# Middle rounds of a graph propagation: four signal groups for the last batch's gathers, and TensorE's start before its add

### What does this kernel compute?

```python
def _L2_gnn_ref(x, edge_index):
    K, ALPHA = 16, 0.1
    ...
    norm = (deg_inv_sqrt[row] * deg_inv_sqrt[col])[:, None]
    h = x
    for _ in range(K):
        h_neighbors = jax.ops.segment_sum(norm * h[row], col, num_segments=N)
        h = (1.0 - ALPHA) * h_neighbors + ALPHA * x
    return h
```

### Which lines change?

The last batch's gathers signal three semaphores of their own beside the common one: columns 0 to 3 the common one, 4 and 5 together, 6, and 7. VectorE waits for each group as it comes to it. For the last column of the last batch VectorE updates S before F. TensorE issues start of batch b+1 ahead of add of batch b, in every batch; at the round's end the matmul into `p_end` comes ahead of the one into `pc`. ScalarE waits for the first values of the round before (`s_z`) at the start of a round.

```diff
--- before.py
+++ after.py
@@ -1912,10 +1912,11 @@
             s_v, s_ix, s_g, s_up, s_s, s_st, s_ss = (sem("r_vector"), sem("r_rows_set"), s_stream[2],
                                                      sem("r_summed"), sem("r_values"), sem("r_stored"), sem("r_sums"))
             s_c, s_h = quad("r_start_loaded"), quad("r_values_loaded")
-            s_end = [sem(f"r_last_gathered_{k}") for k in range(2)]
+            s_end = {j: sem(f"r_last_gathered_{j}") for j in (4, 6, 7)}
             s_pu, s_pv = sem("r_last_parts_summed"), sem("r_last_parts_scaled")
             LB = NB - 1
-            LEFT = 16 * len(s_end)
+            LEFT = 16 * (J - 4)
+            end_of = {4: 4, 5: 4, 6: 6, 7: 7}
             s_cr, s_z, s_zo, s_fv = (sem("r_carry"), sem("r_first_values"), sem("r_first_stored"),
                                      sem("r_vector_first"))
             MID = ROUNDS - 2
@@ -1939,17 +1940,23 @@
                     one(2 * q + 2, 0)
                 one(MID - 1, 1)
 
-            def sums_of(own, h, j, g, S, s_s):
+            def sums_of(own, h, j, g, S, s_s, value_first=False):
 
                 before = S[:, (h - 1) % 2, J - 1, :] if j == 0 else S[:, h % 2, j - 1, :]
-                own.add(V.scalar_tensor_tensor(out=F[:, 0:D], in0=g[:, j, :], scalar=scan_s[:, h, j, 1:2],
-                                               in1=F[:, 0:D], op0=ALU.mult, op1=ALU.add))
+
+                def first():
+                    own.add(V.scalar_tensor_tensor(out=F[:, 0:D], in0=g[:, j, :], scalar=scan_s[:, h, j, 1:2],
+                                                   in1=F[:, 0:D], op0=ALU.mult, op1=ALU.add))
+                if not value_first:
+                    first()
                 last = V.scalar_tensor_tensor(out=S[:, h % 2, j, :], in0=before, scalar=scan_s[:, h, j, 0:1],
                                               in1=g[:, j, :], op0=ALU.mult, op1=ALU.add)
                 if s_s is None:
                     own.add(last)
                 else:
                     last.then_inc(s_s, 1)
+                if value_first:
+                    first()
                 own.settle()
 
             with nc.Block() as block:
@@ -2005,7 +2012,7 @@
                                 return
                             G.sem_inc(s_turn_p)
                             for j in range(J):
-                                done = s_g[h] if j < J - 2 else s_end[j - J + 2]
+                                done = s_end[end_of[j]] if j in end_of else s_g[h]
                                 G.indirect_dma_start(out=g_[:, h % GB, j, :], out_offset=None, in_=y_t[odd],
                                                      in_offset=bass.IndirectOffsetOnAxis(ap=idx_s[:, h, j:j + 1], axis=0)
                                                      ).then_inc(done, 16)
@@ -2037,9 +2044,9 @@
                                 T.matmul(pu[h % 2][1][:, 0:3, :], ident[:], S[:, h % 2, 4:7, :], start=False, stop=True
                                          ).then_inc(s_pu, 1)
                                 after(pe, s_ss, r * NB + b + 1)
-                                T.matmul(pc[:], B[:], S[:, h % 2, J - 1, :], start=True, stop=True).then_inc(s_cr, 1)
                                 T.matmul(p_end[:], ident[:], S[:, h % 2, J - 1, :], start=False, stop=True
                                          ).then_inc(s_up, 1)
+                                T.matmul(pc[:], B[:], S[:, h % 2, J - 1, :], start=True, stop=True).then_inc(s_cr, 1)
                                 return
                             after(pe, s_ss, r * NB + b + 1)
                             for g in range(2):
@@ -2047,7 +2054,7 @@
                                                 start=False, stop=True)
                             last.then_inc(s_up, 1)
                         after(pe, s_s, r * NB)
-                        skewed(pe, (0, add), (-1, start))
+                        skewed(pe, (-1, start), (0, add))
                     rounds(pe, one)
 
                 @block.scalar
@@ -2075,6 +2082,7 @@
                                                     scale=k[:, j, 0:1])
                             last.then_inc(s_s, 1)
                         after(act, s_ss, r * NB)
+                        after(act, s_z, r)
                         skewed(act, (-2, slots), (1, value))
                     rounds(act, one)
 
@@ -2087,12 +2095,12 @@
                             own.base, own.n = r * per_round + b * per_batch, 0
                             after(dve, s_ix, 2 * (r * NB + b) + 2)
                             after(dve, s_up, r * NB + b - 1)
-                            ends = {J - 2: s_end[0], J - 1: s_end[1]} if is_last(b) else {}
-                            s_g.wait(dve, h, gathered(r, n + 1, h, 16 * len(ends)))
+                            ends = s_end if is_last(b) else {}
+                            s_g.wait(dve, h, gathered(r, n + 1, h, LEFT if ends else 0))
                             for j in range(J):
                                 if j in ends:
-                                    dve.wait_ge(ends[j], 16 * (r + 1))
-                                sums_of(own, h, j, g_[:, h % GB], S, None if j < J - 1 else s_ss)
+                                    dve.wait_ge(ends[j], 16 * list(end_of.values()).count(j) * (r + 1))
+                                sums_of(own, h, j, g_[:, h % GB], S, None if j < J - 1 else s_ss, is_last(b) and j == J - 1)
                             dve.wait_ge(s_ss, r * NB + b + 1)
                             assert own.n == per_batch
                             dve.sem_inc(s_turn_v)
```

### Where does the old version spend its time?

The page is one execution under the profiler, slowest core; times in us unless marked ns, Lnnn a source line. Parts: engine busy times, 40 slices in busy tenths (PEclk is TensorE's granted clock), DMA queues, the critical chain, the costliest instruction groups (busy, mean ns, idle before and its releaser), DMA issues. The chain is left out here.

```text
span 14306.0 us, 142166 instructions
## 1 busy us (share of the span) xinstructions
PE 7071.4 (49%) x21306; PEld 4355.3 (30%) x21306; DVE 6243.1 (44%) x24009; ACT 4511.6 (32%) x15400; POOL 8443.5 (59%) x8690
## 2 busy tenths in 40 slices
PE   3457576665644444444444444444444444466222
PEld 2345465444422222222222222222222222244110
DVE  4446795557743333333333333333333333365222
ACT  3457665566621111111111111111111111155222
POOL 4455564444556666656666666666666666655766
PEclk6565567776666666666666666666666666677555
DMA  5667774446744333333333333333333333355222
GB/s 170 210 194 213 225 267 155 144 138 209 228 140 129 94 98 95 96 95 95 95 99 94 95 96 98 97 94 95 96 97 94 96 96 96 105 160 165 64 61 59
DMA packets 970288, 1804.52 MB, mean 126 GB/s; under 512 B 412879, under 2 KB 423549, under 8 KB 970062
## 3 DMA queue, kind: packets, MB, share of 16 engines
q1 hardware_dynamic: 687725, 1384.14, 29.5%
q0 software_dynamic: 282336, 418.19, 13.6%
HBM read 1070.12 MB, written 738.89 MB: 126 GB/s over the span
## 5 line engine op out<-in xcount | busy, mean ns | idle before, releaser
L365 POOL DMA_INDIRECT r_g<-y_t,idx_s x5768 | 5517.2, 957 | 3531.7 <-issue 1940.0
L1945 DVE SCALAR_TENSOR_TENSOR F<-r_g,scan_s,F 128x96 f32<-128x96 f32 x5488 | 1758.3, 320 | 5402.6 <-DMA c_u<-in_L_gnn_ub 1471.0
L2074 ACT ACTIVATE H<-r_pu,kc_e 128x96 f32 (+1 forms) x5474 | 1345.7, 368 | 6960.0 <-DMA wts<-in_edge_weight 4300.5
L2046 PE MATMUL r_pu<-r_S,ident 128*128 128x384 f32 x2688 | 1503.7, 699 | 3099.7 <-remote 1881.1
L2028 PE MATMUL r_pu<-H,ident 128*128 (+2 forms) x2744 | 1540.6, 652 | 1371.2 <-ACT H L2074 1078.9
L2046 PEld LDWEIGHTS r_pu<-r_S,ident 128*128 128x128 f32 x2688 | 663.0, 264 | 3764.2 <-remote 2015.8
L1947 DVE SCALAR_TENSOR_TENSOR r_S<-r_S,scan_s,r_g 128x96 f32<-128x96 f32 x5488 | 1720.5, 314 | 0.5
L2029 PE MATMUL r_pu<-r_c,ident 128*128 128x384 f32 (+1 forms) x2744 | 1405.3, 601 | 0.0
L2028 PEld LDWEIGHTS r_pu<-H,ident 128*128 128x128 f32 x2744 | 664.3, 255 | 2106.5 <-issue 1898.5
L2029 PEld LDWEIGHTS r_pu<-r_c,ident 128*128 128x128 f32 x2744 | 675.8, 246 | 552.9 <-issue 343.8
L806 POOL DMA_INDIRECT kv_t<-seg_s,idx_s x392 | 398.1, 1016 | 349.1 <-ACT seg_s L863 231.3
(11 more groups left out here) (333 smaller groups left out, 12463.2 us busy)
## 6 DMA issues: line engine op xcount, KB each, us to landing
r_c<-c_t SPq DMA_DIRECT2D x686, 384.0 KB
y_t<-H SPq DMA_DIRECT2D x672, 384.0 KB
r_g<-y_t,idx_s POOLq DMA_INDIRECT x5880
kv_t<-n_kv SPq DMA_DIRECT2D x49, 776.0 KB
y_t<-d_yx SPq DMA_DIRECT2D x98, 384.0 KB
agg_t<-e_S SPq DMA_DIRECT2D x49, 416.0 KB
x1s_t<-e_xb SPq DMA_DIRECT2D x50, 384.0 KB
h_t<-e_h SPq DMA_DIRECT2D x50, 384.0 KB
```

The costliest lines, as they stand in the source:

```text
L365: G.indirect_dma_start(out=to(j), out_offset=None, in_=table, in_offset=bass.IndirectOffsetOnAxis(ap=idx_s[:, h, j:j + 1], axis=0)).then_i ...
L1945: own.add(V.scalar_tensor_tensor(out=F[:, 0:D], in0=g[:, j, :], scalar=scan_s[:, h, j, 1:2], in1=F[:, 0:D], op0=ALU.mult, op1=ALU.add))
L2046: last = T.matmul(pu[h % 2][g][:], ident[:], S[:, h % 2, 4 * g:4 * g + 4, :], start=False, stop=True)
L2074: last = A.activation(v[:, j, :], pu[h % 2][j // 4][:, j % 4, :], ACT.Copy, scale=k[:, j, 0:1])
```

### How fast was the old version?

| what | before |
|---|---|
| time, median of 3 | 14278.75 us |
| profiled execution: time, span | 14307.74 us, 14306.0 us |
| GpSimd (POOL) busy | 8443.5 us, 59% |
| TensorE (PE) busy | 7071.4 us, 49% |
| VectorE (DVE) busy | 6243.1 us, 44% |
| ScalarE (ACT) busy | 4511.6 us, 32% |
| gathers of the middle rounds, L365 | 957 ns of one |
| a round: last store of one (7048.36) to that of the next (7658.13) | 609.8 us |
| middle rounds, idle of POOL put down to scan_s L2060 | 1259.6 us, 145 times |

### Did it help?

The edit cost 1.5% of the run time.

The changed kernel takes 14481.85 us (median of 8 runs, 14453.2 to 14509.34), the kernel before on the same chip 14268.92 us (8 runs, 14240.95 to 14303.03). The ratio is 1.0149, 95% interval 1.0134 to 1.0164: 213 us slower, 15.2 us for each of the 14 middle rounds.

What follows compares the result with a forecast made beforehand. GpSimd's gathers set the pace inside rounds, TensorE's order counts at their ends: 18.9 us against 13.8, less small swaps, adds 4 to 4.5 us in each of 14 rounds, about 57 us, giving 14,335 us, range 14,235 to 14,410.

Steps and rivals of the forecast that it cites:

- The dependency: TensorE's order: value, start, add become one chain for each batch, since start(47) precedes add(46) and needs value(45).
- The place of the loss: Round ends: 4 to 4.5 us added per round, times 14, about 57 us; nothing added mid-round.
- The spare of 1.6 us: Mid-round: delayed value(4q) would free its rows at 7313.5, GpSimd wants them at 7315.1, so nothing is added.
- The miss: Mid-round: if the delayed value's rows came too late, 1 us lost in each of some 150 loop turns.
- The term for the ends: Round's end, ScalarE's resumption to last store: 18.9 us against 13.8, less small swaps, 4 to 4.5 us added.
- The chain's length: Round's end: values, starts and adds of batches 45 to 48 in sequence, with issue 0.4, take 18.9 us.
- The small parts: Signal groups and VectorE's order do nothing mid-round; at a round's end two swaps save 0.3 us or so each.
- all landed by then: Round's end: all eight gathers have landed when ScalarE and VectorE resume, so finer signals bring nothing forward.
- The other side: Round's end: add(46) passes before ScalarE's hold, start(48) off the path; 2.5 to 3 us saved per round, 14,240 us; faster 0.23.

### Why the prediction had the direction and not the size

**The cause, outright.** TensorE's order is the whole loss. For each batch TensorE first adds up the old values and the constant part in PSUM (the start), then the new sums (the add), and ScalarE turns the result into the batch's value. With the order put back and the rest of the change kept the kernel took 1.0003 times the time of the kernel before (0.9988 to 1.0018); with the order alone changed, 1.0133 times. Start of batch b+1 needs the value of batch b-1, whose PSUM tile it takes over. Put ahead of add of batch b, it makes that add wait for this value, and TensorE's signal that lets ScalarE make the value often comes late. GpSimd, whose gathers set the pace, then stops after three batches instead of four. With four PSUM tiles, so that no start needs a recent value, the new order took 0.9961 times the time of before, and the old order 0.9959.

**What was forecast.** 14,335 us, 14,235 to 14,410, about 57 us slower. Measured are 14481.85 against 14268.92 us: 213 us slower, outside the range. The direction came right, by another path than the one forecast.

**The dependency was right.** The prediction said that the chain becomes value, start, add for each batch, where it had spanned two batches. The waits show it: the starts wait 3030.0 us for values, against 1015.3 before.

**The place of the loss was wrong, and this step failed.** The prediction charged 4 to 4.5 us to every round's end and nothing to the rest: mid-round the delayed value would free its rows 1.6 us before GpSimd wants them. Measured, the 13 ends grew by 0.5 us each (223.1 to 229.0 us), and the inside of a round by 13.7 us. The spare of 1.6 us was worked out from one release onwards, with every add's signal taken to arrive when the add ends. In this kernel it often does not. In the kernel before, an add that ended at 7274.9 us freed its value only at 7301.64, after GpSimd had stopped issuing gathers at 7296. What saved the old order is that TensorE did the next add meanwhile, so that two values came at once and GpSimd ran four batches between stops. In the new order that next add stands behind a start that needs the held value; GpSimd runs three. Cycles of three batches took 37.42 us in the mean and those of four 48.77, 12.47 against 12.19 us a batch; the difference times the 49 batches of a round is 13.7 us. The hold was in sight (ScalarE held 23.24 us at the round's end), and the prediction used it there, as the reason why an add ran ahead; it was not carried to the hold mid-round (24.09 us before the value at 7301.85).

**The miss had about its price, but was left out.** The prediction said that a mid-round miss would cost 1 us in each of some 150 loop turns, 150 us in all. The loss inside the rounds was 13.7 us in each of 14, about 190. The sum put it at nothing; with the 150 us it would have been 14,485 us, above the range's end of 14,410. What was missed is its form as well: a batch is taken from each cycle, not a delay added to a turn.

**The term for the ends came from one kind of end.** It started from an end with a hold behind the last gather. Seven of the 13 ends were like that, 22.1 to 23.7 us from the last gather to the next round's first; the other six took 10.3 to 10.9. In the changed kernel all took 15.5 to 18.5. At the ends that the prediction had in view the new order was faster, not slower, and the sum of all ends hardly moved.

**The chain's length was the wrong measure.** The prediction added up start 4.6 us, add 1.5 and value 2.0. With half of each start moved off the chain, at equal work, the new order still took 1.0142 times the time of before, so nothing of the loss came back. What counts is the wait for the held value.

**The small parts were rightly put near nothing.** Signal groups, VectorE's swap, the order of the last two matmuls and ScalarE's new wait together gave a ratio of 1.0003. In the changed kernel the last gather's data had landed 1.2 to 1.4 us after the gather's end, and the last batch's sums began 1.9 us after it or later. (In the six short ends of the kernel before the sums did begin before the last gather had ended, so "all landed by then" holds for the long ends only.) The 0.3 us or so that each swap was to save at an end is under what was resolved.

**The other side came in part.** It had an add get through ahead of ScalarE's hold at the end, the last start off the path, and 14,240 us. The hold at the ends did go, but that helped only the seven long ends, and the loss inside the rounds was not in it.

**What stays open.** With half of each start's work left out (the constant part not added) the new order took 0.9901 and the old one 0.9885 times the time of before: less work on TensorE is worth 1% in either order, though its busy share is under 50%, and the order then hardly matters. Long holds were rarer there: of 672 values, those that start over 8 us after their add's record ends were 79 in the new order, against 194 with whole starts, and 13 in the old order, against 314. Why less work makes the holds rarer, and what delays the signals, was not found.

### What carries over to other kernels?

Before moving an instruction ahead of another in an in-order queue, ask what it waits for and whether that wait is ever held up: what stands behind it gets the whole hold, not just the instruction's own time. Work out the cycle between two stops of the engine that sets the pace (here how many batches pass per stop), not the delay after one release. If the order is wanted all the same, take the wait away with deeper buffers: with four PSUM tiles per half both orders took 0.996 times the time of the kernel before.

### What did the runs show of the hardware?

- TensorE's signals can come far behind the records' ends while GpSimd issues gathers. In the kernel before, two adds that end in the records at 7274.9 and 7296.9 us signal at 7301.640 and 7301.766, 5.65 and 5.78 us after GpSimd's last gather ended (7295.99), and VectorE's next sum starts at 7301.66, ScalarE's value at 7301.85. Of 672 values 314 start over 8 us after their add's record ends. Of the 130 adds that ended in a stop of GpSimd of over 4 us none was held that long; the 314 are all among the other 542. In the changed kernel it is none of 29 and 194 of 643, and 189 of these 194 values came only after GpSimd had stopped, in the median 4.4 us after its last gather. This suggests that the gathers cause it, but it was not tested. The profile names the load of a weight, long done, as the releaser of ScalarE's wait; here that name stood for a late signal.
- The Trainium skill, in Perfetto Trace Analysis, section Tensor Engine Instruction, says that a matmul's end in the profile is an estimate and that the semaphore update follows once PSUM has acknowledged the write. The trace agrees that the recorded end is not the signal, with 26.7 us between the two for the first of these adds.
- In that pair the two signals are 0.126 us apart where the adds were 22 us apart: these two held signals came out together.
- The level of time differs between chips: the kernel before took 14322.5, 14072.8 and 14287.0 us on three of them.
